# Values and row sums of cross-attention with tokens as the moving side

## The edit

`values(t)` now takes the values of the two heads of a pair, `Va` without the columns of ones (32 columns), as the stationary side and moves the 128 tokens of the probabilities through them. The output is 32 partitions high, so four pairs go to four column tiles of the array, partitions 0, 32, 64 and 96. The sums come from a second set of eight products with `Vn` (zeros and ones, 32 columns). ScalarE copies the 128x384 result from bank 6 to `heads_T`, TensorE turns it back with three transpositions into bank 6 (`values_turned`), and VectorE reads the values from the first 256 columns and the sums from the third block. The cut diff:

```diff
@@ -174,7 +174,8 @@
         top = sb("top", [P, T, XH])
         rden = sb("rden", [P, T, NPAIR, 2])
         kxT = sb("kxT", [P, CK, S2])
-        Va = sb("Va", [P, NPAIR + 3, 34])
+        Va = sb("Va", [P, NPAIR, 2 * XD])
+        Vn = sb("Vn", [P, CK, 2 * XD])
         route = sb("route", [P, NG * T, E])
         gw = sb("gw", [P, 8, T, 4])
         gs = sb("gs", [P, 4, T])
@@ -277,6 +278,7 @@
         words = [take(NWORD3 + NWORD8).bitcast(I32) for _ in range(PARTS)]
         pad_f = take(E)
         pad_at = [take(E).bitcast(I32) for _ in range(PARTS)]
+        heads_T = take(CK + 1, P)
         scratch = pairs.rearrange("p s t e f -> p (s t e f)")
         xn_x = PT.rearrange("p a b -> p (a b)").rearrange("p (t d) -> p t d", t=T)
         osq = delta
...
@@ -573,14 +575,31 @@
                         full(last, n)
 
                 def values(t):
-                    n = f"pv{t}.{i}"
+                    n = f"pw{t}.{i}"
                     o = open_bank(pe, n, 6)
                     for r in range(2):
                         drained(pe, f"sT{t}{r}.{i}")
-                    for j in range(NPAIR):
-                        r, k = j // 2 % 2, 2 * (j // 4) + j % 2
-                        last = mm(o[:, 34 * j:34 * j + P], PT[:, r, k * P:(k + 1) * P], window(Va[:, :, :], 34 * j),
-                                  start=True, stop=True)
+
+                    def probs(c, j):
+                        k = 2 * c + j % 2
+                        return PT[:, j // 2, k * P:(k + 1) * P]
+
+                    for c in range(CK):
+                        for j in range(4):
+                            mm(o[32 * j:32 * j + 32, c * P:(c + 1) * P], Va[:, 4 * c + j, :], probs(c, j),
+                               start=True, stop=True)
+                    for c in range(CK):
+                        for j in range(4):
+                            last = mm(o[32 * j:32 * j + 32, CK * P:(CK + 1) * P], Vn[:, c, :], probs(c, j),
+                                      start=c == 0, stop=c == CK - 1)
+                    full(last, n)
+
+                def values_turned(t):
+                    drained(pe, f"pw{t}.{i}")
+                    n = f"pv{t}.{i}"
+                    o = open_bank(pe, n, 6)
+                    for c in range(CK + 1):
+                        last = tr(o[:, c * P:(c + 1) * P], heads_T[:, c, :], ident)
                     full(last, n)
 
                 def turned():
...
@@ -714,9 +734,12 @@
                     if x and t == 1:
                         values(0)
                         turned_scores(1)
+                    if x and t == 2:
+                        values_turned(0)
                     if x and t == 3:
                         values(1)
                         masked_scores(2)
+                        values_turned(1)
                         if ahead:
                             front_gram(i + 1, 0)
 
@@ -783,6 +806,9 @@
                     if x and t == 1:
                         values(2)
                         masked_scores(3)
+                        values_turned(2)
+                if x:
+                    values_turned(3)
                 gate_hidden(1, 0)
                 n = f"dmT.{i}"
                 o = open_bank(pe, n, next(body_bank))
...
@@ -930,6 +957,7 @@
                 steps(1)
                 values(t)
                 steps(1)
+                values_turned(t)
             steps(4)
             turned()
             routing()
@@ -1078,6 +1106,13 @@
                         o = filled(act, n)
                         evac(PT[:, c, :], o[:, :], n, ACT.Exp)
 
+                def values(t):
+                    n = f"pw{t}.{i}"
+                    o = filled(act, n)
+                    if t:
+                        filled(act, f"pv{t - 1}.{i}")
+                    evac(heads_T, o[:, 0:(CK + 1) * P].rearrange("p (c t) -> p c t", c=CK + 1), n)
+
                 def routing():
                     for c in range(CK):
                         n = f"x2T{c}.{i}"
...
@@ -1124,7 +1159,10 @@
                     if ahead:
                         front_values(i + 1, t)
                     if x and t == 1:
+                        values(0)
                         probs(1)
+                if x:
+                    values(1)
                 n = f"gm.{i}"
                 o = filled(act, n)
                 evac(gmT[:, :], o[:, :], n)
@@ -1140,8 +1178,12 @@
                         last = act.activation(S[rr, (t + 1) % 2, :, rr],
                                               o[rr, 0:2 * P].rearrange("p (i c) -> p i c", i=2)[:, :, rr], ACT.Copy)
                     free(last, n)
+                    if x and t == 1:
+                        values(2)
                     if x and t == 2:
                         probs(3)
+                    if x and t == 3:
+                        values(3)
                 n = f"dmT.{i}"
                 o = filled(act, n)
                 evac(dmT[0:DH, :], o[0:DH, :], n, scale=1.0 / H)
@@ -1239,14 +1281,16 @@
                     tile_step(at_step[0])
                     at_step[0] += 1
 
-            rows, probs, routing, router, late = cross(NG - 1)
+            rows, probs, values, routing, router, late = cross(NG - 1)
             steps(5)
             rows()
             steps(1 + 1)
             for t in range(T):
                 steps(2)
                 probs(t)
-                steps(2)
+                steps(1)
+                values(t)
+                steps(1)
             steps(4)
             routing()
             router()
@@ -1272,8 +1316,10 @@
             once(pool.memset(vS[:, :, :, :, 0:1], 0.0))
             once(pool.memset(vT[:, :, 0:FS - 1], 0.0))
             once(pool.memset(Va[:, :, :], 0.0))
-            once(pool.memset(Va[0:64, :, 32:33], 1.0))
-            once(pool.memset(Va[64:128, :, 33:34], 1.0))
+            once(pool.memset(Vn[:, :, :], 0.0))
+            for c in range(CK):
+                for r in range(2):
+                    once(pool.memset(Vn[S2 * r:S2 * r + S2, c, 2 * c + r:2 * c + r + 1], 1.0))
             once(pool.memset(pad_row_[:, :], 0.0))
             once(pool.memset(pad_row_[:, D:D + 1], float(4 * NG * GT * P)))
             once(pool.memset(pad_row_[:, D + 1:], -1.0))
@@ -1729,10 +1775,11 @@
                 def values(t):
                     n = f"pv{t}.{i}"
                     o = filled(dve, n)
-                    ov = o[:, 0:NPAIR * 34].rearrange("p (j c) -> p j c", c=34)
-                    link(V.reciprocal(rden[:, t, :, :], ov[:, :, 32:34]))
+                    sums = o[:, CK * P:(CK + 1) * P].rearrange("p (j q) -> p j q", j=4)[:, :, 0:4]
+                    link(V.reciprocal(rden[:, t, :, :].rearrange("p (c j) r -> p j c r", c=CK),
+                                      sums.rearrange("p j (c r) -> p j c r", c=CK)))
                     free(V.tensor_tensor(xo.rearrange("p (j r c) -> p j r c", r=2, c=XD),
-                                         ov[:, :, 0:32].rearrange("p j (r c) -> p j r c", r=2),
+                                         o[:, 0:D].rearrange("p (j r c) -> p j r c", r=2, c=XD),
                                          rden[:, t, :, :].unsqueeze(3).broadcast_to([P, NPAIR, 2, XD]),
                                          ALU.mult), n)
                     drained(dve, n)
```

More of the change, by code:

```diff
@@ L377, in decoder @@
         ffn_loaded = sem("ffn_weights_loaded")
-        N_DVE_SETUP, N_POOL_SETUP, N_MAIN_SETUP = 7, 14, 3
+        N_DVE_SETUP, N_POOL_SETUP, N_MAIN_SETUP = 7, 17, 3
         block = es.enter_context(nc.Block())
@@ L600, in routing @@
                     full(last, n)
-                return context, rows, queries, masked_scores, turned_scores, values, turned, routing
+                return context, rows, queries, masked_scores, turned_scores, values, values_turned, turned, routing
             def late_in(i, up_banks, which=("lg", "lu")):
@@ L668, in body @@
                 if x:
-                    context, rows, queries, masked_scores, turned_scores, values, turned, routing = x
+                    (context, rows, queries, masked_scores, turned_scores, values, values_turned, turned,
+                     routing) = x
                 def solve(q):
@@ L915, in steps @@
                     at_step[0] += 1
-            context, rows, queries, masked_scores, turned_scores, values, turned, routing = cross(NG - 1)
+            (context, rows, queries, masked_scores, turned_scores, values, values_turned, turned,
+             routing) = cross(NG - 1)
             positions(NG - 2)
@@ L1096, in late @@
                         evac(late_g[i][e], o[:, :], n, ACT.Silu)
-                return rows, probs, routing, router, late
+                return rows, probs, values, routing, router, late
             def front_squares(i, ts):
@@ L1113, in body @@
                 if x:
-                    rows, probs, routing, router, late = x
+                    rows, probs, values, routing, router, late = x
                 if i != 1:
```

## The program it belongs to

```python
q = (query @ Wq.T + bq).reshape(n, s, H, d).transpose(0, 2, 1, 3)   # query: layernorm(x)
k = (key @ Wk.T + bk).reshape(n, t, H, d).transpose(0, 2, 1, 3)     # key, value: ctx_1024
v = (value @ Wv.T + bv).reshape(n, t, H, d).transpose(0, 2, 1, 3)
att = jnp.einsum('bhsd,bhtd->bhst', q, k) / jnp.sqrt(jnp.float32(d))
...                                                                  # two masks
prob = jax.nn.softmax(att, axis=-1)
out = jnp.einsum('bhst,bhtd->bhsd', prob, v)
return out.transpose(0, 2, 1, 3).reshape(n, s, e)
```

## The kernel as it stood

| | |
|---|---|
| median of three runs | 1270.78 us (1268.51 to 1271.23) |
| the profiled execution, its own time | 1272.85 us |
| its span in the trace | 1271.0 us |
| TensorE matmul busy | 1086.6 us (85%) |
| TensorE weight load busy (overlaps) | 844.2 us (66%) |
| VectorE busy | 869.1 us (68%) |
| ScalarE busy | 515.2 us (41%) |
| GpSimd busy | 561.8 us (44%) |
| mean granted clock of TensorE | 0.958 of full speed |
| chain that ended last, by engine | TensorE 47%, VectorE 10%, GpSimd 9%, issue 6%, ScalarE 4% |

### Profiler output for the unedited kernel

How to read it: one execution, slowest core, us unless ns; L and a number is a source line. 1 busy time by engine, 2 the same in 40 slices (tenths; PEclk the granted TensorE clock), 3 DMA queues, 4 the chain that set the end, 5 groups by cost and what they waited for, 6 DMA issues and landing times.

```text
span 1271.0 us, 22846 instructions
## 1 busy us (share of the span) xinstructions
PE 1086.6 (85%) x7858; PEld 844.2 (66%) x7858; DVE 869.1 (68%) x2268; ACT 515.2 (41%) x936; POOL 561.8 (44%) x995
## 2 busy tenths in 40 slices
PE   4979879698799899899899899899989879877882
PEld 2646448576677777676686687687777658756772
DVE  4898976854666776866866776777687565636467
ACT  4767754415024412612521531432441336624551
POOL 4243425256037626535634724843750243344442
PEclk9999999888899999999999999999999999989986
DMA  6544350531001601420240250130120452223478
GB/s 167 176 136 141 116 176 34 185 91 67 17 1 43 203 11 43 130 79 26 87 144 1 75 175 1 59 122 1 42 76 9 158 175 84 86 82 109 129 245 308
DMA packets 86785, 127.50 MB, mean 100 GB/s; under 512 B 28304, under 2 KB 62608, under 8 KB 84496
## 3 DMA queue, kind: packets, MB, share of 16 engines
q1 hardware_dynamic: 79472, 106.30, 26.6%
q0 software_dynamic: 7200, 19.74, 4.2%
HBM read 66.47 MB, written 59.55 MB: 99 GB/s over the span
## 4 chain that ended last, share of the span: by engine, by line
PE 47%; DVE 10%; POOL 9%; issue 6%; ACT 4%; another core or an unknown queue 2%; DMA 2%; SPq 0%; ACTq 0%; DVEq 0%; POOLq 0%
PE bank L677 7%; PE bank L582 5%; POOL arena L1406 3%; POOL arena L1408 3%; PE bank L560 3%; PE bank L889 3%; PE bank L506 2%; ACT arena L1056 2%; PE bank L648 2%; PE bank L730 2%; PE bank L546 2%; PE bank L740 2%; PE bank L780 2%; PE bank L657 2%
## 5 line engine op out<-in xcount | busy, mean ns | idle before, releaser
L961 ACT ACTIVATE arena<-bank 128x512 f32<-128x512 f32 (+1 forms) x326 | 171.5, 545 | 456.5 <-PE bank L572 146.0
L1470 POOL DMA_INDIRECT results<-arena x78 | 76.8, 985 | 110.5 <-DVE arena L2092 86.1
L1536 DVE SCALAR_TENSOR_TENSOR arena<-arena,param 128x512 f32<-128x512 f32 x144 | 106.0, 751 | 23.0 <-ACT arena L984 19.6
L1406 POOL TENSOR_TENSOR arena<-arena 128x126 f32<-128x126 f32 (+22 forms) x217 | 91.8, 423 | 37.6 <-DVE arena L1636 22.1
L677 PEld LDWEIGHTS bank<-arena 128*128 128x128 f32 x768 | 93.2, 200 | 5.3 <-issue 4.3
L1390 POOL COPY arena<-arena 32x128 f32<-32x128 f32 x128 | 51.8, 405 | 100.8 <-DVE arena L1626 94.9
L677 PE MATMUL bank<-arena 128*128 128x128 f32 x768 | 94.1, 283 | 0.0
L1408 POOL TENSOR_TENSOR arena<-arena 128x126 f32<-128x126 f32 (+22 forms) x217 | 86.2, 397 | 17.0
L889 PE MATMUL bank<-arena 128*128 128x128 f32 x624 | 87.7, 286 | 0.5 <-ACT arena L1219 0.3
L1342 POOL DMA_INDIRECT slots_x<-arena x64 | 63.3, 989 | 49.6 <-DVE arena L1831 32.3
L889 PEld LDWEIGHTS bank<-arena 128*128 128x128 f32 x624 | 80.7, 202 | 1.8 <-issue 1.6
(11 more groups left out here) (269 smaller groups left out, 2654.4 us busy)
## 6 DMA issues: line engine op xcount, KB each, us to landing
arena<-slots_x SPq DMA_DIRECT2D x78, 129.0 KB
slots_x<-rows_of_no_token SPq DMA_DIRECT2D x8, 1161.0 KB
xt<-x_in SPq DMA_DIRECT2D x16, 512.0 KB, 4.8
kq_T<-kq SPq DMA_DIRECT2D x8, 1024.0 KB, 3.8
kq<-kq_T SPq DMA_DIRECT2D x8, 1024.0 KB
arena<-results SPq DMA_DIRECT2D x32, 256.0 KB
arena<-ffn_in SPq DMA_DIRECT2D x7, 768.0 KB, 4.2
vT<-v_T SPq DMA_DIRECT2D x8, 514.0 KB
```

Of the source, the lines that this page charges most:

```text
L961: free(act.activation(out_, in_, func, **kw), name)
L1406: own.link(pool.tensor_tensor(tmp, rows32[:, m0:, k].unsqueeze(2).broadcast_to([P, nm, k]), units[:, 0:k, k].unsqueeze(1).broadcast_to([P, ...
L1470: pool.indirect_dma_start(results[:, :], bass.IndirectOffsetOnAxis(ap=dest[:, n % YS:n % YS + 1], axis=0), ys[:, n % YS, :], None).then_in ...
L1536: ins = V.scalar_tensor_tensor(cv[:, k % 4, :], pre[:, j, d:d + GT], param[:, at + d:at + d + 1], cv[:, k % 4, :], ALU.mult, ALU.add)
```

## Timing with the edit

The kernel now needs 0.97% less time.

The kernel became faster: 1256.68 us median of eight runs (1255.54 to 1258.54) against 1268.59 us for the kernel before in eight runs (1266.91 to 1271.94). The ratio is 0.9903, 95% interval 0.989 to 0.9915, so about 12 us. The two traced executions are further apart than that (1272.85 and 1253.21 us, spans 1271.0 and 1251.4 us), because the stage over the experts' tiles at the end differs by several us from one execution to the next (from the last body's end it took 255.6 us in the traced execution of the kernel before and 248.1 us in that of the kernel after); the medians count.

The account below looks back on a forecast made before the run. TensorE was taken to set the pace: products 1.15, transpositions 0.73 and shape change 0.2 make 2.08 against 1.94 us a tile, 4.5 us more over 32, about 2 us back; 1274 us predicted, range 1262 to 1292.

Parts of the forecast that it names:

- TensorE sets the pace: Where the change acts, TensorE bounds the kernel, busy for 85% of the span.
- products in different column tiles overlap: Read from a 64 wide pair of tiles: eight products took 0.87 us, against 1.45 us one after the other.
- the price of the three transpositions: Turning a token tile's result on TensorE: about 0.73 us for three, from a row of four at 0.98 us.
- the price of the sixteen products: New values block of a token tile, four column tiles: 1.15 us, from a range of 0.9 to 1.4 us.
- The bound of the block: Old values block of a token tile: 1.94 us of TensorE, 32 times, almost all of it on the path.
- TensorE having other work while ScalarE copied: Between products and turning, TensorE mostly has 1 us or more of other work; the copy takes about 0.55 us.
- the change of shape: Change of tile shape before or behind the new block on TensorE: 0.2 us added per tile, an estimate.
- the one of 0.32 us: TensorE's idle wait for VectorE at a group's last turning: 0.32 us, about 2 us back in seven groups.
- the strongest way to the other side: Four tiles overlap entirely, shape changes are free: block 1.63 us, 10 us saved, kernel 1261 us; chance of faster 0.29.
- the bad case: Only two tiles overlap: 2.3 us of products, 1.1 us more per tile, kernel about 1305 us; chance of slower 0.47.

## Looking back

### Why the prediction was wrong

The forecast was slower by about 3 us; the kernel became faster by 12. That TensorE sets the pace and that products in different column tiles overlap was right. What failed are terms of the sum: the price of the three transpositions above all, the price of the sixteen products, and waits of TensorE that the sum put at nothing.

**Main cause.** On TensorE, 1.44 us of work per token tile, shape changes included, replaced 1.90 us (means over the four places in a body). The old block of eight float32 products, sixteen instructions, took 0.11 us for each: cutting its moving side from 128 to 34 columns left it at 1.85 us where it had taken 1.94, and the kernel stayed where it was (ratio 1.0004). The new block has twice the products, but in four column tiles at once they take eight steps of 0.115 us, 1.01 us with the way out. That the overlap does this, and not the narrow stationary blocks, was shown by order alone: with the same products sorted so that neighbours share a column tile, the block took 2.39 us and the kernel 1297.5 us in a single run, 41 more. The four tiles make 1.8 us a body. Five of the bodies were 2.1 to 2.8 us shorter, the rest being short waits of TensorE for VectorE that went, among them 0.30 us ahead of the second tile's values and 0.32 us ahead of the averaging over heads.

**The bound of the block, right.** The prediction had the values of a tile as 1.94 us of TensorE time on the path, 32 times. On the path they were; their length was 1.78 to 1.98 us by place. The 1.94 us of the place it read held a change of shape, which it added for the new block alone. It also counted on TensorE having other work while ScalarE copied; that held in all bodies but the last.

**The price of the products, too high.** The prediction took 1.15 us for the sixteen products and 0.2 us for the change of shape; they measured 0.92 and at most 0.19 us, 0.24 us less in all, 8 us over 32 tiles. The overlap was read rightly from eight products in column tiles 64 wide, but its strength was guessed in the middle of a range whose lower end was right. The Trainium skill, TensorEngine Tiling (Array Packing), section Tiling Modes, says that a change of tiling mode drains the engine; the trace agrees in that such a change costs time, about 0.10 us on either side. The same page of the Trainium skill, section Overview, gives a speedup of up to 4 times where the small dimension is at most 32; here eight steps stand for 32 instructions, the full four, as long as neighbours are in different tiles.

**The price of the transpositions, the term that was furthest off.** The prediction took 0.73 us for three, from a row with four products by the identity, eight instructions in 0.98 us. A transposition is one instruction and a float32 product two: three took 0.33 to 0.42 us. The kernel before has transpositions of blocks 128x128 in its trace, four in four instructions and 0.46 us:

```profile
490.20 0.63 PE L572 MATMUL bank<-const,arena 128*128 128x128 f32 x4 [0.70 <-DVE arena L1726]
490.66 0.39 PE L776 MATMUL bank<-wt,kq 128*128 128x128 f32 x2
```

This and the products make 2.08 us forecast against 1.44 measured, 0.64 us a tile, which turns 4.5 us of forecast loss over 32 tiles into 15 us of gain (1.90 less 1.44 us).

**The waits for VectorE, put at nothing but for one.** In the kernel the transpositions weigh less than in the sum. Written as products, the turning took 0.66 to 0.77 us, as the prediction had it, and the kernel only about 3 us more (ratio 0.9926 against 0.9903, with intervals that overlap). At 1259.3 us it was still about 10 us under the kernel before and 15 us under the forecast. So a turning as dear as forecast would not have saved the forecast: of the 17 us between it and the result the turning is about 3, the products are about 8 by the sum, and much of the rest is waits of TensorE for VectorE. In that run three of them were gone, 1.1 us a body; the prediction counted the one of 0.32 us, rightly, and put the others, 0.30 and 0.49 us, at nothing, about 5 us over seven bodies. Why VectorE was in time there wasn't tested.

**The case against, named but not weighed.** The prediction named as the strongest way to the other side 1.63 us a tile and 1261 us, and as the bad case two overlapping tiles and 1305 us. The first was the nearer one, and gave too little gain still, for the same transpositions and waits.

**Where about 5 us of the gain went.** Up to the start of the last body the two traces were 15.5 us apart. The last body took 101.7 us instead of 98.4: the copy on ScalarE is a new hand-over in the middle of TensorE's order, and there ScalarE and VectorE stood still for 7 us each while GpSimd issued eight indirect stores of padding rows. TensorE waited 3.3 us and its granted clock then was about 0.5 for ten us. With the stores moved some 19 us later, this kernel took 1251.7 us, 5 us less (ratio 0.9862, interval to 0.9885, against 0.9903, from 0.989), with a last body of 96.0 us, though TensorE then waited 2.9 us for them at the body's end. The same move in the kernel before gave no gain (ratio 1.0017). There ScalarE stood still for 10 us in the same stretch, and TensorE lost 1.7 us by it. So the change exposed TensorE to a stall that the kernel before mostly hid. The prediction said that TensorE should rarely wait for the copy, from ScalarE's 41% of busy time; an average says nothing of one 7 us gap. What keeps the engines idle is open: the trace names only an unknown releaser. With every product cut in two, TensorE itself stopped five times inside its block during these stores, waiting for no engine. That the stores are what sets it off in this place is shown, how they do so is not.

### What to carry to other kernels

Count instructions in a row before taking its price for another operation: here a float32 product was two, a transposition one. With narrow results, try the narrow operand on the stationary side, spread over column tiles, with neighbours in the program in different tiles; here it paid even though it doubled the products. When a block gets shorter, list the waits around it as well: here they were up to a third of a body's gain. A new hand-over between two engines can cost nothing in most places and still 5 us at one: look at every gap of the engine that must answer, not at its busy share.

### What the runs showed of the hardware

- Order within column tiles decides whether the tiling pays: the same sixteen products took 1.01 us when neighbours were in different tiles and 2.39 us when four in a row shared one, more than the 1.78 to 1.98 us of the eight products that they replace. In the order of 2.39 us, two tiles at a time still ran side by side for 12 of the 20 steps.
- In the 128-wide shape a float32 product with 34 moving columns is hardly cheaper than one with 128 (1.85 against 1.94 us for eight). In 32-wide tiles cutting every product in two halves of 64 moving columns, with twice the weight loads, cost 0.02 us for sixteen, and 0.2 us in the four blocks of the last stage.
- After a wait of 3.3 us of TensorE, the granted clock was 0.50 and 0.53 for ten us and then 1.00; the trace of the same kernel without that wait has 1.00 in the mean over the body. Waits of 0.85 and 1.08 us in the last body of the kernel before left it at 1.00 in one trace, and in that of the same kernel with 34 moving columns it was 0.80, 0.85 and 0.66 in 5 us stretches after them.
- While GpSimd issued eight indirect stores, one each 1.27 us, ScalarE started nothing for 6.7 to 11.5 us in every trace that has them in their old place (10.3 us in the kernel before, 7.1 us after), with "remote" as the releaser.
